# Gated cross-attention with routed experts on one core: the query/key front of a batch begins earlier, into four stack buffers loaded by halves

## The edit

The front's slots are renamed so that from batch 3 on it begins eight slots earlier against its batch (batch 2: three slots, batch 1: as before; the load of the stack one slot more each). There are four stack buffers in place of three. The stack is loaded by halves of the head pairs, each half with a semaphore of its own, so four transfers of half the size replace two, and the ninth peak unit has a wait of its own. In a slot SyncE issues the stores and the stack load ahead of the maxima, no longer behind them. Batch 2's front goes through `post_ps`. The first large input loads take batches 1 and 2 together; the slot list starts four slots later, so eight idle matmuls at the start are gone.

```diff
 AT = dict(
-    statistics1=-22, root1=-21, norm1=-21, turn_xn=-18, xnT=-18, project_qk=-17, qk=-17,
-    part0=-17, rest=-16, part1=-16, part2=-15, store0=-16, store1=-15, store2=-14, load_stack=-12,
+    statistics1=-28, norm1=-28, turn_xn=-26, xnT=-26, project_qk=-25, qk=-25,
+    part0=-25, rest=-24, part1=-24, part2=-23, store0=-24, store1=-23, store2=-22, load_stack=-21,
...
-    biased=4, ...                  variance=11,
+    biased=5, ...                  variance=10,
...
-    mask0=22, mask1=24, mask2=26, mask3=28,
+    mask0=22, mask1=25, mask2=26, mask3=29,
...
-FIRST_SLOT = -16
+FIRST_SLOT = -12
...
+NEARER = {1: 8, 2: 5}
+def place(work, batch):
+    return SLOTS * batch + AT[work] + (NEARER.get(batch, 0) if work in FRONT else 0)
...
-        stack = [... for i in range(3)]
+        stack = [... for i in range(STACKS)]          # STACKS = 4
+        turned = [post_ps if b in (0, 2) else front_ps for b in range(NB)]
+        projected = [post_ps if b == 2 else front_ps for b in range(NB)]
...
-            sp.dma_start(x_sb[:, TILES:2 * TILES], x[:, TILES:2 * TILES]).then_inc(x_in[1], DMA)
+            sp.dma_start(x_sb[:, TILES:3 * TILES], x[:, TILES:3 * TILES]).then_inc(x_in[1], DMA)
...
             def load_stack(batch):
-                sp.wait_ge(parts_out, parts_landed(batch))
-                wait(sp, st_mm, batch - 3, UNITS, UNITS)
+                sp.wait_ge(parts_out[batch % 2], parts_landed(batch))
+                wait(sp, st_mm, batch - STACKS, UNITS, UNITS)
...
-                for r in range(2):
-                    src = qk_scr[batch][:, :, :, r].rearrange("k s d p q -> (s d) k (p q)")
-                    dst = stack[batch % 3][r * GROUP:r * GROUP + HROWS].rearrange("z k p q -> z k (p q)")
-                    sp.dma_start(dst, src).then_inc(stack_in[batch % 3], DMA)
+                for half in range(2):
+                    pairs = slice(half * HALF, (half + 1) * HALF)
+                    for r in range(2):
+                        src = qk_scr[batch][:, :, :, r, pairs].rearrange("k s d p q -> (s d) k (p q)")
+                        dst = stack[batch % STACKS][r * GROUP:r * GROUP + HROWS, :, pairs].rearrange("z k p q -> z k (p q)")
+                        sp.dma_start(dst, src).then_inc(stack_in[batch % STACKS][half], DMA)
...
             for slot in range(FIRST_SLOT, LAST_SLOT):
-                for half in range(2):                 # load_max: now behind load_stack
-                    b = due(slot, f"load_max{half}")
-                    if b is not None:
-                        load_max(b, half)
...
-            act.dma_start(ctxT[:, 1], ctxT_in[:, 1]).then_inc(c_in[1], DMA)
+            act.dma_start(ctxT[:, 1:3], ctxT_in[:, 1:3]).then_inc(c_in[1], DMA)
...
-                        if s == 0:
-                            pe.wait_ge(stack_in[peak_batch % 3], stack_landed(peak_batch))
+                        if s % 8 == 0:
+                            pe.wait_ge(stack_in[peak_batch % STACKS][s // 8], stack_landed(peak_batch))
```

More of the change, by code:

```diff
@@ L28 @@
 SLOTS = 8
+STACKS = 4
 SCALE = float(HD) ** -0.5
@@ L46 @@
     scores=-2, values0=0, values1=2, values2=4, values3=6,
-    biased=4, o=7, turn_o=8, normalise=8, turn_attn=9, attnT=9, project_o=10, residual=10, variance=11,
+    biased=5, o=7, turn_o=8, normalise=8, turn_attn=9, attnT=9, project_o=10, residual=10, variance=10,
     norm2=11, turn_x2=13, x2T=13, route=14, choose_a=14, choose_b=15, lexp=16, locate=16, counts=15, lsum=17,
     kept=16, gate=18, turn_kept=18, keptT=18, store_mask=18, load_mask=19,
-    mask0=22, mask1=24, mask2=26, mask3=28,
+    mask0=22, mask1=25, mask2=26, mask3=29,
     expert0=25, expert1=27, final0=27, expert2=29, expert3=31, final1=31, store_out=32)
-FIRST_SLOT = -16
+FIRST_SLOT = -12
 LAST_SLOT = SLOTS * (NB - 1) + 33
 TWO_ONES = 1.0019378662109375
+FRONT = ("statistics1", "norm1", "turn_xn", "xnT", "project_qk", "qk", "part0", "rest", "part1", "part2",
+         "store0", "store1", "store2", "load_stack")
+NEARER = {1: 8, 2: 5}
+def place(work, batch):
+    return SLOTS * batch + AT[work] + (NEARER.get(batch, 0) if work in FRONT else 0)
 def due(slot, work):
-    batch, rest = divmod(slot - AT[work], SLOTS)
-    return batch if rest == 0 and 0 <= batch < NB else None
+    for batch in range(NB):
+        if place(work, batch) == slot:
+            return batch
+    return None
 def pair_of(slot, work):
@@ L115, in build @@
         rest = sb("rest", [P, 2, SEQ])
-        stack = [sb(f"stack{i}", [P, 2, PAIRS, SEQ], BF16) for i in range(3)]
+        stack = [sb(f"stack{i}", [P, 2, PAIRS, SEQ], BF16) for i in range(STACKS)]
         vaug = [sb(f"vaug{i}", [P, TILES, H, 32]) for i in range(3)]
@@ L164, in build @@
             sem("wqk_in"), sem("wvo_in"), sem("we_in"), sem("pars_in"), sem("be_loaded"))
-        parts_out = sem("parts_out")
-        stack_in = [sem(f"stack_in{i}") for i in range(3)]
+        parts_out = [sem("parts_out0"), sem("parts_out1")]
+        stack_in = [[sem(f"stack_in{i}_{half}") for half in range(2)] for i in range(STACKS)]
         max_in = [sem("max_in0"), sem("max_in1")]
@@ L210, in parts_landed @@
         def parts_landed(batch):
-            return max(0, 6 * (batch + 1) - 3) * DMA
+            return (6 * (batch // 2 + 1) - (3 if batch % 2 == 0 else 0)) * DMA
         def stack_landed(batch):
-            return (2 * (batch // 3 + 1) + (2 if batch % 3 == 0 else 0)) * DMA
+            return (2 * (batch // STACKS + 1) + (2 if batch % STACKS == 0 else 0)) * DMA
         block = es.enter_context(nc.Block())
@@ L233, in store_part @@
                     src = parts[batch % 2][:, part, t, :].unsqueeze(1).broadcast_to(list(dst.shape))
-                    sp.dma_start(dst, src).then_inc(parts_out, DMA)
+                    sp.dma_start(dst, src).then_inc(parts_out[batch % 2], DMA)
             def store_first(part, t):
@@ L242, in store_first @@
                 sp.wait_ge(ready, (1, 3, 4)[part] if t == 1 else 1)
-                sp.dma_start(dst, src).then_inc(k0_out if t == 1 else parts_out, DMA)
+                sp.dma_start(dst, src).then_inc(k0_out if t == 1 else parts_out[0], DMA)
             def load_first(t):
-                sp.wait_ge(k0_out if t == 1 else parts_out, 3 * DMA)
+                sp.wait_ge(k0_out if t == 1 else parts_out[0], 3 * DMA)
                 if t == 1:
                     sp.wait_ge(stack_ones, 1)
-                for r in range(2):
-                    src = qk_scr[0][t, :, :, r].rearrange("s d p q -> (s d) (p q)")
-                    dst = stack[0][r * GROUP:r * GROUP + HROWS, t].rearrange("z p q -> z (p q)")
-                    sp.dma_start(dst, src).then_inc(stack_in[0], DMA)
+                for half in range(2):
+                    pairs = slice(half * HALF, (half + 1) * HALF)
+                    for r in range(2):
+                        src = qk_scr[0][t, :, :, r, pairs].rearrange("s d p q -> (s d) (p q)")
+                        dst = stack[0][r * GROUP:r * GROUP + HROWS, t, pairs].rearrange("z p q -> z (p q)")
+                        sp.dma_start(dst, src).then_inc(stack_in[0][half], DMA)
@@ L254, in load_stack @@
             def load_stack(batch):
-                sp.wait_ge(parts_out, parts_landed(batch))
-                wait(sp, st_mm, batch - 3, UNITS, UNITS)
-                if batch < 3:
+                sp.wait_ge(parts_out[batch % 2], parts_landed(batch))
+                wait(sp, st_mm, batch - STACKS, UNITS, UNITS)
+                if batch < STACKS:
                     sp.wait_ge(stack_ones, batch + 1)
-                for r in range(2):
-                    src = qk_scr[batch][:, :, :, r].rearrange("k s d p q -> (s d) k (p q)")
-                    dst = stack[batch % 3][r * GROUP:r * GROUP + HROWS].rearrange("z k p q -> z k (p q)")
-                    sp.dma_start(dst, src).then_inc(stack_in[batch % 3], DMA)
+                for half in range(2):
+                    pairs = slice(half * HALF, (half + 1) * HALF)
+                    for r in range(2):
+                        src = qk_scr[batch][:, :, :, r, pairs].rearrange("k s d p q -> (s d) k (p q)")
+                        dst = stack[batch % STACKS][r * GROUP:r * GROUP + HROWS, :, pairs].rearrange("z k p q -> z k (p q)")
+                        sp.dma_start(dst, src).then_inc(stack_in[batch % STACKS][half], DMA)
@@ L267, in load_max @@
                 for r in range(2):
-                    sp.dma_start(stack[batch % 3][r * GROUP + HROWS:r * GROUP + SROWS, 0, pairs, :],
+                    sp.dma_start(stack[batch % STACKS][r * GROUP + HROWS:r * GROUP + SROWS, 0, pairs, :],
                                  mT[half][2 * HALF * r:2 * HALF * (r + 1), :]).then_inc(max_in[half], DMA)
@@ L290, in _ @@
             load_first(0)
-            sp.dma_start(x_sb[:, 2 * TILES:], x[:, 2 * TILES:]).then_inc(x_in[2], DMA)
-            sp.dma_start(ctxT[:, 2:], ctxT_in[:, 2:]).then_inc(c_in[2], DMA)
```

(41 more changed lines are left out.)

## The computation

```python
def _L0_xattn_ref(query, key, value, Wq, bq, Wk, bk, Wv, bv, Wo, bo):
    Q = (query @ Wq.T + bq).reshape(B, S, H, Hd).transpose(0, 2, 1, 3)
    K = (key @ Wk.T + bk).reshape(B, S, H, Hd).transpose(0, 2, 1, 3)
    V = (value @ Wv.T + bv).reshape(B, S, H, Hd).transpose(0, 2, 1, 3)
    scores = jnp.einsum('bhqd,bhkd->bhqk', Q, K) * scale
    out = jnp.einsum('bhqk,bhkd->bhqd', jax.nn.softmax(scores, axis=-1), V)
    return out.transpose(0, 2, 1, 3).reshape(B, S, D) @ Wo.T + bo
...
def _L0_ffn_ref(x, wg, W, b):      # C = T // Ee, tokens over an expert's capacity are dropped
    probs = jax.nn.softmax(xt @ wg, axis=-1)
    mask = jax.nn.one_hot(jnp.argmax(probs, axis=-1), Ee)
    locations = jnp.cumsum(mask, axis=0) - mask
    mask = mask * (locations < C)
    gate = jnp.sum(probs * mask, axis=-1)
    ...
    exp_out = jnp.einsum('ech,efh->ecf', exp_in, W) + b[:, None, :]
    out = jnp.einsum('tec,ecf->tf', combine, exp_out)
...
x = x + jnp.tanh(g_xattn[0]) * _L0_xattn_ref(_layernorm(x), ctx_1024, ctx_1024, ...)
x = x + jnp.tanh(g_ffn[0]) * _L0_ffn_ref(_layernorm(x), ...)
```

## Baseline

| | before |
|---|---|
| time, median of 3 runs | 211.72 us (209.91 to 214.89) |
| profiled execution | 209.91 us, span 208.2 us |
| TensorE matmul busy | 172.4 us, 83% of the span |
| VectorE, GpSimd, ScalarE busy | 124.2, 114.7, 99.1 us |
| mean granted TensorE clock | 0.91 of full speed |
| peaks on TensorE, first to last | 16.8 to 163.4 us |
| stack load from scratch, issue to landing | 5.7 us (median of 14, batches 1 to 7) |

### Its profile

One profiled execution on the slowest core, in us unless ns is written; L12 is line 12 of the kernel. 1 busy time (PEld: TensorE's weight loads), 2 busy tenths in 40 slices (PEclk: granted clock), 3 DMA queues, 4 the chain that ended last, 5 costly groups with the idle time before them and its releaser, 6 DMA issues. The chain is left out here.

```text
span 208.2 us, 4727 instructions
## 1 busy us (share of the span) xinstructions
PE 172.4 (83%) x1637; PEld 106.6 (51%) x1637; DVE 124.2 (60%) x328; ACT 99.1 (48%) x227; POOL 114.7 (55%) x230
## 2 busy tenths in 40 slices
PE   7777997865996978679898988998698999847384
PEld 2432234333543544346665665666375667646384
DVE  2865863664496479568867965886596730423100
ACT  3230035566367477576766575665375756211000
POOL 4555315276508172957688497954328439568360
PEclk9996555899589699999999999999999999999957
DMA  5389552517052625525270565447003012030300
GB/s 177 113 212 368 174 114 43 153 18 139 3 151 50 106 63 191 122 37 155 109 151 15 167 178 80 130 139 155 15 29 107 0 31 101 28 102 25 127 0 25
DMA packets 19206, 21.35 MB, mean 103 GB/s; under 512 B 1616, under 2 KB 16240, under 8 KB 19184
## 3 DMA queue, kind: packets, MB, share of 16 engines
q1 hardware_dynamic: 18608, 20.54, 37.1%
q10 hardware_dynamic: 576, 0.53, 0.8%
HBM read 13.56 MB, written 7.37 MB: 101 GB/s over the span
## 5 line engine op out<-in xcount | busy, mean ns | idle before, releaser
L684 DVE TENSOR_REDUCE negmax<-peak_ps 128x2 f32<-128x512 f32 x128 | 82.3, 686 | 42.0 <-PE peak_ps L878 41.8
L555 ACT ACTIVATE probs<-st_ps 128x512 f32<-128x512 f32 x128 | 69.7, 595 | 55.8 <-PE st_ps L888 55.7
L878 PE MATMUL peak_ps<-stack 48*128 48x256 bf16 x256 | 44.6, 298 | 17.9 <-DMA stack<-qk_scr 10.5
L878 PEld LDWEIGHTS peak_ps<-stack 48*128 48x128 bf16 x256 | 20.0, 100 | 46.9 <-DVE negmax L684 18.5
L888 PE MATMUL st_ps<-stack 50*128 50x256 bf16 x256 | 42.6, 288 | 0.0
L995 PE MATMUL y_ps<-weT,masked 128*128 128x128 f32 x256 | 37.1, 294 | 4.3 <-POOL masked L449 2.8
L449 POOL TENSOR_TENSOR masked<-x2T,mask 128x512 f32<-128x512 f32 x32 | 36.9, 1160 | 3.7 <-DMA mask<-mask_scr 3.5
L917 PE MATMUL o_ps<-probs,vaug 128*32 128x256 f32 x512 | 37.2, 405 | 0.0
L995 PEld LDWEIGHTS y_ps<-weT,masked 128*128 128x128 f32 x256 | 33.7, 206 | 6.3 <-POOL masked L449 3.9
L404 POOL CAST mneg<-negmax 128x16 bf16<-128x16 f32 x16 | 3.2, 198 | 50.4 <-DVE negmax L684 50.4
L888 PEld LDWEIGHTS st_ps<-stack 50*128 50x128 bf16 x256 | 19.4, 98 | 1.9 <-issue 0.8
(11 more groups left out here) (116 smaller groups left out, 209.7 us busy)
## 6 DMA issues: line engine op xcount, KB each, us to landing
stack<-qk_scr SPq DMA_DIRECT2D x14, 384.0 KB, 5.7
mask<-mask_scr SPq DMA_DIRECT2D x8, 512.0 KB, 3.5
qk_scr<-parts SPq DMA_DIRECT2D x16, 192.0 KB, 2.2
qk_scr<-parts SPq DMA_DIRECT2D x16, 128.0 KB, 2.2
qk_scr<-parts SPq DMA_DIRECT2D x16, 64.0 KB, 1.9
out<-res SPq DMA_DIRECT2D x8, 128.0 KB, 1.9
stack<-qk_scr SPq DMA_DIRECT2D x4, 192.0 KB, 3.8
x_sb<-in_x SPq DMA_DIRECT2D x1, 768.0 KB, 6.4
```

The costliest lines, as they stand in the source:

```text
L555: nc.scalar.activation(probs[:, s], st_ps[s % 2][:], ACT.Exp, scale=SCALE).then_inc(exp_ready, 1)
L684: nc.vector.tensor_reduce(negmax[:, half, :, r, p], peak_ps[s % 2][:].rearrange("z (t k) -> z t k", t=TILES), axis=AX.X, op=ALU.max, negat ...
L878: made = nc.tensor.matmul(peak_ps[s % 2][:, t * SEQ:(t + 1) * SEQ], stack[batch % 3][rows, 0, pair, t * P:(t + 1) * P], stack[batch % 3][r ...
```

## A guess before measuring

The prediction took TensorE's in-order queue to set the pace, busy 18.54 of 20 us in the middle of the run. It summed 211.7 - 1 - 5 + 2 - 1.5 to about 206 us, range 201 to 211.

## On the chip

The kernel now needs 6.2% more time.

The changed kernel takes 225.93 us (median of 12 runs, 223.6 to 233.69) against 214.36 us (209.91 to 218.19) for the kernel before, run beside it: a ratio of 1.062, 95% interval 1.054 to 1.069. The ratios in this document leave out each kernel's slow executions, so they are not quite the quotients of the medians (1.054 here). The changed kernel is slower, outside the range of 201 to 211 us: its fastest run is above the slowest of the kernel before. The profiled execution of the changed kernel took 228.76 us, some 3 us over its median, and that of the kernel before 209.91 us, its fastest run and some 4 us under its median. So the two profiles lie 18.8 us apart where the medians lie 11.6 us apart, and differences between them are read as sizes, not to the microsecond.

The account below looks back on a forecast made before the run.

Parts of the forecast that it names:

- TensorE's first peaks of a batch waited for the stack: First peaks of batches: of 10.5 us waiting for the stack, the 6.8 us at batches 2 and later should vanish.
- 5 us of this would become time: First peaks: of the 6.8 us of stack waits, 5 us counted as gain, some waits reappearing on VectorE's reduction.
- the order of the maxima and the stack load would add about 1 us of waits: SyncE's order: with the stack load ahead, the 3.5 us of waits on the maxima may grow by 1 us.
- The strongest way to the other side: Each batch's maxima queue behind its neighbour's four stack transfers: 12 us over eight batches, about 216 us; slower by over 2%: 0.09.
- a shorter wait at batch 2 would keep the clock up from 50 to 60 us: TensorE at 50 to 60 us, granted 0.66 of the clock: a higher clock may give 1 to 2 us back.
- the fronts crowding into the early half-clock stretch cost about 1 us: Fronts of batches 2 and 3 fall where TensorE, at half clock, is busy 7.75 of 8 us: 1 us lost.

## Afterwards

### Why the prediction was wrong

The prediction was 206 us with a chance of 0.58 for faster by over 2%. The kernel became 6.2% slower.

The main cause: SyncE's load of the stack, 768 KB a batch, was moved from just behind the first half's maxima of another batch to one slot ahead of them. The maxima are two transfers of 4 KB that TensorE needs two slots later for the scores, and with it for the peaks that alternate with them. Behind the stack load they took 4.7 and 5.1 us from issue to use in two of the holes, against 2.5 us with nothing large ahead, and at the first of these holes SyncE also issued them 3.2 us late because it was at the stores and the stack load. One number shows it: with the stack load two slots later and nothing else changed the kernel takes 208.12 us, 0.984 of the time before, in place of 1.062; with the stack load one slot later and the maxima put ahead of stores and stack load within a slot it takes 204.86 us, 0.952. Conversely, the old kernel with only the stack load put one slot sooner and, with the stores, ahead of the maxima takes 234.59 us, 1.084.

Point by point:

- That TensorE's first peaks of a batch waited for the stack, and that the early front would end this: right. These waits went from 10.5 to 1.5 us, and stayed at 1.5 us in the kernel of 204.86 us. (The load of batch 2 starts four slots sooner, not three as the prediction has it; nothing hangs on this.)
- That 5 us of this would become time, because VectorE's reductions would take up some of it: sized too small rather than too large. TensorE's waits on these reductions did not grow (2.6 us before, 1.6 us after, 1.9 us with the maxima first), and with the maxima first the kernel is 10.0 us faster than before. How much of these 10 us is the stack waits was not measured by itself.
- That the order of the maxima and the stack load would add about 1 us of waits: this is the step that failed. The waits on the maxima went from 3.5 us to 16.8 us, and those that the view calls issue, mostly the same wait, from 1.1 us to 10.3 us: some 22 us more in place of 1. Idle time ahead of the peaks grew by 12.4 us net of the 9 us that the stack waits gave back.
- The strongest way to the other side had been named: the maxima behind the stack transfers, 1.5 us per batch, about 216 us. The mechanism was right and the size too small. The largest holes were 7.1, 4.25, 3.98 and 3.57 us. The prediction gives no working for the 1.5 us. It is near the 1.75 us that SyncE takes to issue the four transfers; what counted was the time until 4 KB behind them landed.
- That a shorter wait at batch 2 would keep the clock up from 50 to 60 us and give back 1 to 2 us: right for that stretch, where the granted clock went from 0.66 to 0.98 (0.90 with the maxima first), and wrong for the whole run. Behind the new holes of 7.09, 3.57 and 3.98 us the clock was low where it had been at or near 1.00: from 88 to 124 us it was 1.00 before and 0.78 after, and 0.93 with the maxima first. TensorE was busy 6.8 us longer in total, with eight idle matmuls less to do. In the two kernels with the stack load behind the first half's maxima it was busy 174.5 and 175.1 us, against 172.4 us before and 179.2 us after the change.
- That the fronts crowding into the early half-clock stretch cost about 1 us: not measured by itself. It can't be large beside the rest, since a kernel with the same early fronts takes 204.86 us. The halves of the stack load were not taken back alone either.

Between SyncE's list and the transfers in flight the second is the larger. With the maxima issued by ScalarE on its own queue, 0.04 us after the copy, the kernel still took 223.03 us, TensorE's waits on the maxima were still 18.6 us, of 27.1 us in the changed kernel, and the largest hole was 3.98 us. The Trainium skill, page "DMA: Bandwidth & Descriptors", section "Queues, rings and completion order", says that a transfer's semaphore is raised by a strongly ordered write which lands only after the earlier writes of the same transfer engine, across its queues. By that, another queue need not free the maxima from what a transfer engine has already taken of the stack. The trace agrees as far as it goes: 5.9 us from issue to use on the other queue, 5.1 us on the shared one. What part of the 5 us is that ordering and what part the engines' plain occupation is open.

### What to carry to other kernels

When a large transfer is moved, look at which small and urgent ones it now precedes: a few KB that an in-order engine waits for should be issued first and the bulk load, which has slack, behind it. A load made early enough to be off the critical path can be moved back a little: here two slots cost 1 us of waits on the stack (2.5 us against 1.5) and were worth 8 points of time. A transfer's price in this schedule was what it did to the landing of the next one, not its issue time, and behind the large holes that it tore into TensorE's queue the granted clock was low as well.

### What the hardware showed that was not expected

- The maxima, 4 KB a transfer, took 2.5 us from issue to use with nothing large ahead, and in the five holes behind a stack load in the changed kernel 3.8 to 5.7 us, with 768 KB of stack, or stack and 512 KB of mask, issued ahead of them.
- Issuing them from another engine's queue did not help them past these (5.9 us in the hole timed). The Trainium skill, page "DMA: Bandwidth & Descriptors", section "Issuing engines are not separate DMA queues", says that transfers from all engines run on the same transfer engines and that spreading them saves only issue time. The trace agrees: 223.03 us against 225.93 us.
- A hole of 3.57 us in TensorE's work, in a stretch that stood at 1.00 before the change, was followed by 0.50 of the clock from 97 to 105 us, with TensorE busy all of these 8 us.
